# The far right bias of the scores enters through the product that subtracts the maximum, on two spare rows

**Profile.** The page is one execution under the profiler, slowest core; times in us unless marked ns, Lnnn a source line. Parts: engine busy times, 40 slices in busy tenths (PEclk is TensorE's granted clock), DMA queues, the critical chain, the costliest instruction groups (busy, mean ns, idle before and its releaser), DMA issues.

```text
span 1508.6 us, 29011 instructions
## 1 busy us (share of the span) xinstructions
PE 1431.5 (95%) x10495; PEld 813.6 (54%) x10496; DVE 927.9 (62%) x1952; ACT 682.6 (45%) x1010; POOL 1180.3 (78%) x542
## 2 busy tenths in 40 slices
PE   6889999999999999999999999999999999998992
PEld 1545555555555555555555555555555555554781
DVE  6776666766676756766677656766676666750111
ACT  2445445544554445454455445454545454443330
POOL 0479999888888888888888888888888888888004
PEclk9999999999999999999999999999999999999555
DMA  6000110001000000001000100000000200010342
GB/s 160 2 3 15 39 31 3 8 2 53 2 8 1 33 23 3 7 1 54 1 8 1 49 8 3 7 25 30 1 3 1 93 12 1 1 29 1 91 122 68
DMA packets 41803, 37.80 MB, mean 25 GB/s; under 512 B 7010, under 2 KB 38114, under 8 KB 41635
## 3 DMA queue, kind: packets, MB, share of 16 engines
q1 hardware_dynamic: 40642, 33.87, 7.5%
q0 software_dynamic: 1024, 2.10, 0.5%
HBM read 29.91 MB, written 6.05 MB: 24 GB/s over the span
## 4 chain that ended last, share of the span: by engine, by line
PE 86%; DVE 6%; issue 5%; POOL 2%; DMA 1%; ACT 0%; ACTq 0%; POOLq 0%; SPq 0%; DVEq 0%
PE sc L647 29%; PE ob L653 27%; PE mb L630 11%; PE pb L614 4%; DVE mx L1126 4%; PE pb L662 2%; PE pb L670 2%; PE pb L623 2%; PE sc L863 2%; PE pb L638 1%; PE pb L679 1%; PE ob L875 1%; PE pb L875 1%; POOL xs L581 1%; POOL p_sum L559 1%
## 5 line engine op out<-in xcount | busy, mean ns | idle before, releaser
L559 POOL TENSOR_TENSOR p_sum<-p_sum,probs 128x1024 f32<-128x1024 f32 x448 | 1066.0, 2379 | 119.7 <-ACT probs L958 56.6
L1126 DVE TENSOR_REDUCE mx<-mb 128x2 f32<-128x1024 f32 x331 | 404.6, 1222 | 202.6 <-PE mb L630 202.5
L653 PE MATMUL ob<-probs,v_sb 128*64 128x512 f32 x2048 | 489.3, 599 | 0.0
L960 ACT ACTIVATE probs<-sc 128x1024 f32<-128x1024 f32 x256 | 248.6, 1023 | 360.7 <-PE sc L647 203.8
L1131 DVE CUSTOM_DVE_ANT_0 mb<-mb,max_tables_sb 128x512 f32<-128x512 f32 x346 | 232.7, 710 | 154.2 <-issue 154.1
L957 ACT ACTIVATE probs<-sc,e_near 128x512 f32<-128x512 f32 x256 | 176.3, 689 | 303.7 <-PE sc L647 193.5
L630 PE MATMUL mb<-k_hi,q_hi 64*128 64x512 f32 x1008 | 230.0, 451 | 23.7 <-DVE mx L1126 17.4
L653 PEld LDWEIGHTS ob<-probs,v_sb 128*64 128x64 f32 x2048 | 134.8, 137 | 199.5 <-issue 189.1
L630 PEld LDWEIGHTS mb<-k_hi,q_hi 64*128 64x128 f32 x1008 | 94.7, 184 | 252.6 <-issue 154.6
L647 PE MATMUL sc<-q_hi,k_hi 64*128 64x512 f32 x1024 | 204.1, 394 | 1.0 <-ACT m_row L913 0.9
L647 PE MATMUL sc<-q_lo,k_hi 64*128 64x512 f32 x1024 | 202.4, 391 | 0.0
(11 more groups left out here) (125 smaller groups left out, 937.2 us busy)
## 6 DMA issues: line engine op xcount, KB each, us to landing
max_tables_sb<-bias_by_distance SPq DMA_DIRECT2D x16, 576.0 KB, 4.3
w_sb<-in_L_ffn_w SPq DMA_DIRECT2D x58, 128.0 KB, 2.1
e_near<-bias_by_distance SPq DMA_DIRECT2D x16, 384.0 KB, 4.3
sorted_tokens<-zeros SPq DMA_DIRECT2D x1, 1856.0 KB, 12.9
sorted_outputs<-xs SPq DMA_DIRECT2D x7, 256.0 KB, 2.5
y<-in_L_attn_hidden_states SPq DMA_DIRECT2D x4, 256.0 KB, 3.8
out<-y SPq DMA_DIRECT2D x1, 1024.0 KB, 5.1
wqkv<-in_L_attn_Wk SPq DMA_DIRECT2D x8, 64.0 KB, 1.9
```

The costliest lines, as they stand in the source:

```text
L559: pool.tensor_tensor(s[:, :, :], s[:, :, :], ring(r)[:, :, :], ALU.add).then_inc(p_summed, 1)
L653: mm = pe.matmul(ob[rows(h), :], v_sb[vpar][:, u, rows(h)], ring(T * c + u)[:, h, :], start=(u == 0), stop=(u == T - 1), tile_position=(0, ...
L960: act.activation(p[:, :, :], s[:, :, :], ACT.Exp).then_inc(exp_done, 1)
L1126: dve.tensor_reduce(mx[c % 2][:, :, at, b], bank[:, :, :], AX.X, ALU.max).then_inc(mb_done, 1)
```

**Timings so far.**

- median of 3 runs: 1512.23 us
- the profiled execution: time, span: 1510.4 us, 1508.6 us
- TensorE (PE) busy: 1431.5 us, 95%
- GpSimd (POOL) busy: 1180.3 us, 78%
- VectorE (DVE) busy: 927.9 us, 62%
- ScalarE (ACT) busy: 682.6 us, 45%
- chain that ended last: PE 86%, DVE 6%, issue 5%, POOL 2%, DMA 1%

**Task.**

```python
scores = jnp.einsum('bhqd,bhkd->bhqk', q, k)
bias = rel_emb[buckets].transpose(2, 0, 1)[None]      # buckets: of key position minus query position
attn = jax.nn.softmax((scores + bias).astype(jnp.float32), axis=-1)
out = jnp.einsum('bhqk,bhkd->bhqd', attn, v)
out = out.transpose(0, 2, 1, 3).reshape(B, S, H * Dh) @ Wo
x = x + out + moe(xn)                                 # softmax router, best expert of 14, GELU
```

**Modification.** The bias is split into a high and a low part, which stand in rows 1 and 2 of each head's half of `right_row` (row 0 holds the ones); `m_row` holds ones in the same rows, since `mcol` is filled with -1 there and is negated when it is copied. A tile on the right side multiplies by `right_row` in place of `one_row`, and its exponential is one activation over both heads. VectorE builds `right_row` with `right_base`: once ahead of the first maxima near the diagonal, and for each further pair in the pair before it, after block 6 of the last chunk. TensorE waits for it at a pair's first scores. The activations no longer read `e_near`, and its next load waits for one thing less. One small constant more is loaded, and two more fills run on GpSimd.

```diff
@@ build, tiles
+        right_row = [sb(f"right_row{p}", [P, P], F32R) for p in range(2)]
+        row_masks = sb("row_masks", [P, 3])
+        right_high = sb("right_high", [P, 1], F32R)
+        right_low = sb("right_low", [P, 1])
+        right_col = sb("right_col", [P, 1])
@@ sync
+            sp.dma_start(row_masks[:, :], consts[:, ROWS:CW]).then_inc(late_in, 16)
...
                     sp.wait_ge(near_added, NEARS * (i + 1))
-                    sp.wait_ge(exp_done, UNITS * i + T * (CH - 1) + RIGHTS)
                     load_enear(i + 1)
@@ gpsimd
             fill(mcol[:, :, :], 0.0)
+            for h in range(2):
+
+                fill(mcol[:, :, h * HALF + 1:h * HALF + 3], -1.0)
@@ tensor
             def scores(par, c, u):
+                base_row = right_row[par] if right_based(c, key_tile(u)) else one_row
                 keys, cols = slice(u * P, (u + 1) * P), slice(c * QB, (c + 1) * QB)
                 terms = [(k_hi[par][:, keys], q_hi[:, cols]), (k_hi[par][:, keys], q_lo[:, cols]),
-                         (k_lo[par][:, keys], q_hi[:, cols]), (one_row[:, :], m_row[c % 2][:, :])]
+                         (k_lo[par][:, keys], q_hi[:, cols]), (base_row[:, :], m_row[c % 2][:, :])]
...
+                            if (c, u) == (0, 0):
+                                pe.wait_ge(right_set, i + 1)
@@ scalar
             def exponential(i, first, c, u):
                 n = UNITS * i + T * c + u
-                if (c, u) == (0, 0):
-                    act.wait_ge(enear_in, 32 * (i + 1))
...
                 p, s = ring(T * c + u), sc[u % 2]
-                if right_based(c, key_tile(u)):
-                    act.activation(p[:, 0, :], s[:, 0, :], ACT.Exp, bias=near_right[0])
-                    act.activation(p[:, 1, :], s[:, 1, :], ACT.Exp, bias=near_right[1]).then_inc(exp_done, 1)
-                else:
-                    act.activation(p[:, :, :], s[:, :, :], ACT.Exp).then_inc(exp_done, 1)
+                act.activation(p[:, :, :], s[:, :, :], ACT.Exp).then_inc(exp_done, 1)
@@ vector
+            def right_base(i, rpar):
+
+                steps = 4 * i
+                for h in range(2):
+                    r = dve.tensor_copy(right_high[rows(h), :], e_max[h][rows(h), 0:1])
+                r.then_inc(right_step, 1)
+                dve.wait_ge(right_step, steps + 1)
+                for h in range(2):
+                    r = dve.tensor_tensor(right_low[rows(h), :], e_max[h][rows(h), 0:1], right_high[rows(h), :].bitcast(F32),
+                                          ALU.subtract)
+                r.then_inc(right_step, 1)
+                dve.scalar_tensor_tensor(out=right_col[:, :], in0=row_masks[:, 1:2], scalar=right_high[:, :].bitcast(F32),
+                                         in1=row_masks[:, 0:1], op0=ALU.mult, op1=ALU.add).then_inc(right_step, 1)
+                dve.wait_ge(right_step, steps + 3)
+                dve.scalar_tensor_tensor(out=right_col[:, :], in0=row_masks[:, 2:3], scalar=right_low[:, :],
+                                         in1=right_col[:, :], op0=ALU.mult, op1=ALU.add).then_inc(right_step, 1)
+                dve.wait_ge(right_step, steps + 4)
+                dve.tensor_scalar(right_row[rpar][:, :], ones[:, :], right_col[:, 0:1], None, ALU.mult).then_inc(right_set, 1)
...
                     if n == FIRST_NEAR:
+                        dve.wait_ge(fixed_set, FIXED)
+                        dve.wait_ge(late_in, 96)
                         dve.wait_ge(emax_in, 32)
+                        right_base(0, 0)
                     row_maxima(max_bank(n), 0, n, n + 1)
...
+                        if (c, b) == (CH - 1, BLOCKS - 2) and not last:
+                            dve.wait_ge(emax_in, 32 * (i + 2))
+                            right_base(i + 1, 1 - par)
```

More of the change, by code:

```diff
@@ L49 @@
 IDENT, TRI, RANK, THR, TILES = GW, GW + P, GW + 2 * P, GW + 2 * P + E, GW + 2 * P + E + T
-CW = TILES + MT
+ROWS = TILES + MT
+CW = ROWS + 3
 KEY, QRY, VAL, DEN, SPREAD, PROJ, MROW, SORTED, LOGITS, PREFIX = range(10)
@@ L77 @@
 NEARS = len(NEAR_UNITS)
-RIGHTS = sum(1 for kt in range(T) if right_based(CH - 1, kt))
 def nears_to(c, u):
@@ L239, in build @@
         max_right = [e_max[h][:, 0:1] for h in range(2)]
-        near_right = [e_near[:, h, 0, 0:1] for h in range(2)]
         mx = [sb(f"mx{p}", [P, 2, TC, CH]) for p in range(2)]
@@ L336, in build @@
         mcol_done = sem("mcol_done")
+        right_step = sem("right_step")
+        right_set = sem("right_set")
         route = sem("route")
@@ L714, in front_task @@
                     pe.wait_ge(xt_copied, CH)
-                    pe.wait_ge(late_in, 80)
+                    pe.wait_ge(late_in, 96)
                     mm = choices(bank)
@@ L1018, in choose @@
                 dve.wait_ge(front_ready, [kind for kind, _, _ in FRONT].index(LOGITS) + 1)
-                dve.wait_ge(late_in, 80)
+                dve.wait_ge(late_in, 96)
                 dve.tensor_reduce(lmax[:, :], lg, AX.X, ALU.max).then_inc(route, 1)
@@ L1279 @@
 HIGHS = CH + CH
-FIXED = 16
+FIXED = 18
 def constants():
@@ L1304, in constants @@
     c[:, THR:TILES] = P * np.arange(T)
-    c[:, TILES:CW] = np.arange(MT)
+    c[:, TILES:ROWS] = np.arange(MT)
+    for h in range(2):
+        c[h * HALF:h * HALF + 3, ROWS:CW] = np.eye(3)
     return c
```

**Estimate beforehand.** TensorE, busy 1431.5 of 1508.6 us, was taken to bound the kernel. Seven pairs at 5 us gave 35 us, plus 1 in the front, less 1 for ScalarE: 1547 us, range 1521 to 1563.

**After the run.** The edit cost 3.5% of the run time.

The changed kernel takes 1565.94 us (median of 6 runs, 1561.76 to 1569.52) against 1513.94 us before (6 runs, 1507.77 to 1516.58). The ratio is 1.0348, with a 95% interval of 1.0324 to 1.0371: slower by 52 us. That is 19 us over the predicted 1547 us and 3 us above the top of its range.

What follows compares the result with a forecast made beforehand.

Steps and rivals of the forecast that it cites:

- Bound and place: TensorE, busy 1431.5 of 1508.6 us, bounds; VectorE has no slack after block 6 of each last chunk, so insertions stop TensorE.
- The price of a pair: After block 6 of the last chunk, in seven pairs: the builder costs 1.5 to 6.5 us each, taken as 5.
- the discount: In each pair's builder: 5 us taken, with 6.5 the top, since some steps may slip through one GpSimd gap together.
- What waits: In VectorE's builder: three steps taking a per-partition scalar seem to wait for GpSimd, until 683.6, 686.1 and 688.5.
- the shorter activations: On ScalarE, right-based tiles: one activation of 1.02 us for two of 0.69, about 0.35 us off each; counted 1 us.

**Why the prediction was right in kind and too small.**

The change was forecast to cost 35 us (1547 us, range 1521 to 1563), and it cost 52 us (1565.94 us).

**The main cause.** In each of seven pairs VectorE builds the rows with small dependent instructions between two maxima, where it has no slack. Three of them wait for additions that run on GpSimd, and TensorE stands still for 6.34 us, 6.77 in the first pair. With GpSimd's additions left out there, the same instructions took 0.2 to 0.3 us each in six pairs, TensorE waited 0.28 us, and the kernel took 1507.51 us, against 1514.38 before. With the builder only in the front it took 1508.67 us, and the kernel before with only the builder added took 1565.87 us. The builder inside the pairs is the whole loss.

**Bound and place: right.** The prediction said that TensorE bounds the kernel and that whatever VectorE inserts at the end of a pair's last chunk, ahead of a maximum that TensorE waits for, stops it. With the builder moved in four parts to four earlier blocks of the same chunk, where VectorE has time to spare, its steps still took 5.25 us of a pair (6.39 at one place), and the kernel took 1512.36 us against 1514.38.

**The price of a pair: the step that failed.** The prediction read 1.5 to 6.5 us a pair, the top being three waits for additions in a row, and then took 5, "since some steps may slip through one gap together". One step did slip through, but a step that the prediction had not counted among those that wait, the subtraction, waited in its stead. Three waits remained, and TensorE stood for 6.34 us: 44 us for seven pairs, where 35 were taken. The top of the bounds was the reading of the rows; the discount had no row behind it. By 44 us in place of 35 the forecast would have been 1556 us, still inside its range; past the range it was carried by the next term. (The builder's small instructions were counted as eight; there are seven, which changes nothing in the sum.)

**The clock: a term that was missing.** While TensorE stood for 6.34 us its granted clock fell to 0.50, and it worked at that for 3.3 us in the pair where the stall ended at 751.79, and for 3 to 6 us in the seven pairs. Its busy time rose by 12.6 us for as many instructions, about 1.8 us a pair; the prediction had nothing for that. Its waits behind maxima rose by 44.0 us. The two make 56.6 us, against 54.0 in the span, since two smaller waits of TensorE shrank by 2.8 us. No run held the clock up under the same stall, so the share of the clock is read from the trace and not tested apart.

**What waits: named wrongly.** The prediction held a per-partition scalar operand to be what waits for GpSimd. The subtraction has none, and a pair's two took 1.39 us instead of 0.32; the casts, with one tensor, took 0.30 us for two while an addition ran. With the three forms rewritten so that each reads one tensor from SBUF and takes the rest as per-partition scalars, each took 0.27 us or less under an addition, and the kernel took 1522.48 us. Nor is it the kind of instruction: another TENSOR_TENSOR, with one input in SBUF and one in PSUM, ran under an addition in 0.69 us, and all 32 of it took 0.68 to 0.69. The Trainium skill, SBUF — State Buffer, "Who interferes with whom", says that a VectorE instruction with two SBUF inputs contends with a GpSimd instruction that reads SBUF, because the second input comes through the read interface that they share; the traces agree, with small steps of 0.15 to 0.22 us that took up to 2.3 us under additions of 2.38 us.

The last step, over 128x128, reads one tensor and yet took 2.45 us, and 0.28 with no addition running. In the rewritten kernel it took 1.31 us in the one pair where it started well inside an addition, and ended with it. So it waits too; no run isolates what in its form makes it. The Trainium skill, SBUF — State Buffer, "Who interferes with whom", lists `tensor_scalar` among those that can use both ports for one tensor and then contend as well. The traces are in line with that: the 128x128 form waited, and the 128x1 and 64x1 forms of the same instruction did not.

**ScalarE: right in kind.** The prediction gave 1 us to the shorter activations, since ScalarE has slack. It read 0.35 us off ScalarE for each of 256 tiles from the durations; the busy time fell by 54.8 us, 0.21 us a tile, for the second of a tile's two activations starts about 0.6 us behind the first, before its 0.69 us are over. With the rows built only in the front, the kernel was about 5 us below the one before (interval 1 to 8), of which the activations' share is not known; and with only the builder added it took as long as the changed kernel, so that saving did not show there.

**What to carry to other kernels.**

Before putting a small VectorE instruction between steps that TensorE waits for, look at what GpSimd is doing there: with two tensors from SBUF, 0.15 us of work became up to 2.3 us, and dependent ones each waited for an addition of their own. Spread such steps over places with slack, or write them with one tensor and per-partition scalars: in the 128x1 and 64x1 forms that took 0.27 us or less under the same additions, though not in a 128x128 form. Spreading brought the loss to nothing, rewriting to 8 us. When rows give a chain of waits with its ends, take its sum rather than a discount, and add what the clock costs after a stop of several microseconds, here about 1.8 us for each stop of 6.34.

**What the runs showed of the hardware that was not expected.**

A wait for GpSimd does not need a large instruction: a subtraction of 64x1 elements with two tensors from SBUF took up to 2.34 us under an addition and 0.15 us without one. With one tensor a 64x1 form took 0.21 us under an addition, and a 128x128 form waited. The gap between two additions let one waiting step through, and the next dependent step, ready about 0.25 us later, met the next addition: 0.22 us for the one from 745.54, 2.33 us for the one from 745.79. A stop of 6.34 us brought the granted clock to 0.50, for 3 to 6 us of work after it; with stops of 1.22 to 1.80 us at the pairs' ends the clock was 1.00 on average from the first to the last of them.
